# Causal mask of a transposed attention score: added by a second matmul before the exponential, or zeroed afterwards by another engine

## The edit

Two constants in bfloat16 are made once at the start: a copy of the identity and `future`, which holds -3.0e38 where the key is later than the query and 0 elsewhere. In the diagonal steps TensorE adds `identity x future` to the first 128 columns of each head's scores, in the same accumulation. POOL's zeroing and its semaphore are gone, and `pv` waits for the exps in every step.

```diff
+            done(pool.tensor_copy(ident_bf[:, :], ident[:, :]), 5)
+            done(pool.memset(future[:, :].bitcast(F32), 0.0), 6)
+            done(pool.affine_select(out=future[:, :], in_=future[:, :], compare_op=ALU.is_ge, fill=LOW, base=0,
+                                    pattern=[[1, P]], channel_multiplier=-1), 7)
...
+                diagonal = kb >= 4 * c
                 for h in (0, 1):
                     mm = pe.matmul(st[hp][:, h, 0:w], K4[:, g, 2 * hp + h, kb * P:(kb + 1) * P],
-                                   Q4[:, g, 2 * hp + h, q0:q0 + w], start=True, stop=True)
+                                   Q4[:, g, 2 * hp + h, q0:q0 + w], start=True, stop=not diagonal)
+                if diagonal:
+                    for h in (0, 1):
+                        mm = pe.matmul(st[hp][:, h, 0:P], ident_bf[:, :], future[:, :], start=False, stop=True)
                 mm.then_inc(s_st, 1)
...
-                if kb >= 4 * c:
-                    pe.wait_ge(s_diag, TB * n + kb + 1)
-                else:
-                    pe.wait_ge(s_exp, 2 * (n * NS + s) + 4)
+                pe.wait_ge(s_exp, 2 * (n * NS + s) + 4)
...
-            def mask(b, i):
-                s = i % NS
-                c, kb = STEPS[s]
-                if kb < 4 * c:
-                    return
-                pool.wait_ge(s_exp, 2 * (b * NB + i) + 4)
-                pool.sem_inc(apart["pool"], 1)
-                part = PT[:, s % 3, :, 0:P]
-                pool.affine_select(out=part, in_=part, compare_op=ALU.is_ge, fill=0.0, base=0,
-                                   pattern=[[0, GH], [1, P]], channel_multiplier=-1).then_inc(s_diag, 1)
-                pool.wait_ge(s_diag, TB * G * b + TB * (i // NS) + kb + 1)
```

More of the change, by code:

```diff
@@ L106, in project_heads @@
     X, ident, Q4, K4, Vg = keep["X"], keep["ident"], keep["Q4"], keep["K4"], keep["Vg"]
-    tri, Vone = keep["tri"], keep["Vone"]
+    tri, Vone, ident_bf, future = (keep[k] for k in ("tri", "Vone", "ident_bf", "future"))
     with ExitStack() as ctx:
@@ L150, in _ @@
                     sp.dma_start(rope[:, :, :], io["rope"]).then_inc(s_w, 16)
-            sp.wait_ge(s_c, 6)
+            sp.wait_ge(s_c, 9)
             for w, dst in enumerate((Q4, K4)):
@@ L188, in _ @@
                                     base=0, pattern=[[-1, P]], channel_multiplier=1), 4)
[L190 to L195, removed]
+            done(pool.tensor_copy(ident_bf[:, :], ident[:, :]), 5)
+            done(pool.memset(future[:, :].bitcast(F32), 0.0), 6)
+            done(pool.affine_select(out=future[:, :], in_=future[:, :], compare_op=ALU.is_ge, fill=LOW, base=0,
+                                    pattern=[[1, P]], channel_multiplier=-1), 7)
+            done(pool.memset(pads[:, :, :].bitcast(F32), 0.0), 8)
+            done(pool.memset(pads[96:99, 1, :], 1.0), 9)
+            done(pool.memset(Vone[:, 0, :, :, :], 0.0), 10)
+            done(pool.memset(Vone[:, 1, :, :, :], 0.0), 11)
+            done(pool.memset(Vone[:, :, :, :, HD:HD + 1], 1.0), 12)
             with pool.Fori(0, B // 2) as p:
@@ L369, in causal_attention @@
 def causal_attention(nc, io, keep):
-    ident, Q4, K4, Vg, Vone, tri = (keep[k] for k in ("ident", "Q4", "K4", "Vg", "Vone", "tri"))
+    ident, Q4, K4, Vg, Vone, tri, ident_bf, future = (
+        keep[k] for k in ("ident", "Q4", "K4", "Vg", "Vone", "tri", "ident_bf", "future"))
     NB = G * NS
@@ L396, in causal_attention @@
         s_st, s_exp = m.sem("scores_ready"), m.sem("exps_done")
-        s_diag = m.sem("diagonal_masked")
         s_pv = m.sem("pv_done")
@@ L660, in _ @@
             split_max(0, first=True)
-            for i in range(ST_LEAD):
-                mask(0, i)
             def body(b, last):
@@ L666, in body @@
                     g, s = i // NS, i % NS
-                    if not (last and i + ST_LEAD >= NB):
-                        mask(b, i + ST_LEAD)
                     if not (last and g == G - 1):
@@ L1877, in build @@
             keep["tri"] = a.sb("tri", [P, 4 * P])
+            keep["ident_bf"] = a.sb("ident_bf", [P, P], BF16)
+            keep["future"] = a.sb("future", [P, P], BF16)
             keep["Q4"] = a.sb("q_operands", [P, G, GH, S], BF16)
```

## What the kernel has to compute

```python
scores = jnp.einsum('bhqd,bhkd->bhqk', q, k) * scale
causal = jnp.triu(jnp.ones((S, S), dtype=bool), k=1)
scores = jnp.where(causal, -jnp.inf, scores)
attn = jax.nn.softmax(scores, axis=-1)
out = jnp.einsum('bhqk,bhkd->bhqd', attn, v)
```

## The kernel as it stood

| | before |
|---|---|
| median of 3 runs | 1478.43 us (1477.71 to 1481.07) |
| span of the profiled execution | 1479.0 us |
| stretch 300 to 430 us of it (steady attention), 130 us: PE busy | 111.83 us |
| same stretch, DVE busy | 101.07 us |
| same stretch, ACT busy | 76.95 us |
| same stretch, POOL busy | 27.29 us |
| same stretch, granted TensorE clock | 0.96 of full |

### One profiled run, no edit

One profiled execution on the slowest core, in us unless ns is written; L12 is line 12 of the kernel. 1 busy time (PEld: TensorE's weight loads), 2 busy tenths in 40 slices (PEclk: granted clock), 3 DMA queues, 4 the chain that ended last, 5 costly groups with the idle time before them and its releaser, 6 DMA issues. The chain is left out here.

```text
span 1479.0 us, 22241 instructions
## 1 busy us (share of the span) xinstructions
PE 967.5 (65%) x5483; PEld 531.9 (36%) x5531; DVE 998.4 (68%) x2720; ACT 578.4 (39%) x909; POOL 410.3 (28%) x378
## 2 busy tenths in 40 slices
PE   6505788888888899884430399055666767643891
PEld 3301222222222232221430399033455555532780
DVE  6606787868877888861872144372899999978227
ACT  2310366655655566664010155032333434321451
POOL 3430112212222211221345300620454554522001
PEclk9755699989999999997655699577787887865895
DMA  9230011111111111003503122100300000000001
GB/s 215 108 132 37 2 48 48 56 43 55 55 64 46 58 58 48 20 24 91 186 0 103 46 60 57 54 16 14 124 8 9 7 9 7 0 2 0 0 1 57
DMA packets 50323, 72.84 MB, mean 49 GB/s; under 512 B 7340, under 2 KB 35628, under 8 KB 47276
## 3 DMA queue, kind: packets, MB, share of 16 engines
q1 hardware_dynamic: 48172, 67.44, 13.8%
q0 software_dynamic: 2048, 4.20, 0.9%
HBM read 41.08 MB, written 24.38 MB: 44 GB/s over the span
## 5 line engine op out<-in xcount | busy, mean ns | idle before, releaser
L589 ACT ACTIVATE p_probs<-p_st 128x1024 f32<-128x1024 f32 (+3 forms) x384 | 301.4, 812 | 193.1 <-PE p_st L474 187.6
L489 PE MATMUL p_sq<-k_operands,q_operands 96*128 96x512 bf16 (+3 forms) x768 | 247.2, 352 | 94.8 <-DVEq L565 46.3
L556 DVE TENSOR_REDUCE p_half_max<-p_sq 128x1 f32<-128x512 f32 x256 | 170.1, 685 | 60.9 <-PE p_sq L489 60.9
L474 PE MATMUL p_st<-q_operands,k_operands 128*128 128x512 bf16 (+3 forms) x721 | 180.1, 328 | 27.5 <-ACT p_negmax L595 12.0
L489 PEld LDWEIGHTS p_sq<-k_operands,q_operands 96*128 96x128 bf16 x768 | 74.3, 98 | 334.7 <-DVE p_rowmax L561 196.9
L1463 POOL TENSOR_TENSOR p_term_pairs<-p_band_terms 128x2048 bf16<-128x2048 bf16 x32 | 139.6, 4362 | 191.2 <-DVE p_band_terms L1485 189.3
L561 DVE CUSTOM_DVE_ANT_0 p_sq<-p_sq,tri,p_half_max 128x256 f32<-128x256 f32 (+3 forms) x256 | 143.1, 559 | 63.4 <-DVE p_rowmax L561 33.7
L512 PE MATMUL p_o_ps<-p_probs,v_with_ones 128*32 128x512 f32 (+3 forms) x1536 | 165.5, 503 | 0.4 <-POOL p_probs L652 0.3
L1499 DVE CUSTOM_DVE_ANT_0 p_f<-p_factor,p_x 128x1024 f32<-128x1024 bf16 x32 | 148.8, 4650 | 5.5 <-issue 1.1
L561 DVE CUSTOM_DVE_ANT_0 p_sq<-p_sq,tri 128x128 f32<-128x128 f32 (+3 forms) x256 | 127.6, 499 | 26.1 <-PE p_sq L489 24.3
L652 POOL TENSOR_SCALAR_AFFINE_SELECT p_probs<-p_probs 128x512 f32<-128x512 f32 x128 | 81.5, 637 | 218.2 <-ACT p_probs L589 214.5
(11 more groups left out here) (197 smaller groups left out, 1404.3 us busy)
## 6 DMA issues: line engine op xcount, KB each, us to landing
q_operands<-q_parts SPq DMA_DIRECT2D x48, 192.0 KB
k_operands<-k_parts SPq DMA_DIRECT2D x48, 192.0 KB
heads_out<-p_o_sb SPq DMA_DIRECT2D x32, 256.0 KB, 2.4
w_all<-in_w SPq DMA_DIRECT2D x2, 2048.0 KB, 16.2
f_w<-in_f_w SPq DMA_DIRECT2D x2, 2048.0 KB, 9.9
q_parts<-p_split SPq DMA_DIRECT2D x4, 768.0 KB, 8.3
k_parts<-p_split SPq DMA_DIRECT2D x4, 768.0 KB, 9.9
sorted_in<-p_zeros SPq DMA_DIRECT2D x1, 2560.0 KB, 10.5
```

What stands on the lines that cost most here:

```text
L474: mm = pe.matmul(st[hp][:, h, 0:w], K4[:, g, 2 * hp + h, kb * P:(kb + 1) * P], Q4[:, g, 2 * hp + h, q0:q0 + w], start=True, stop=True)
L489: pe.matmul(sq[(4 * ms + j) % 3][:, 0:w], Q4[0:96, g, ms // 3, qb * P:(qb + 1) * P], K4[0:96, g, ms // 3, k0:k0 + w], start=True, stop=Tru ...
L556: dve.tensor_reduce(part, bank[:, 0:w], AX.X, ALU.max).then_inc(s_max, 1)
L589: act.activation(PT[:, s % 3, 2 * hp:2 * hp + 2, 0:w], st[hp][:, :, 0:w], ACT.Exp, scale=SCALE).then_inc(s_exp, 1)
```

## Expected

Attention was taken as bound by TensorE and VectorE holding each other through the three banks of the maxima. From 1478.4 us, +14 us for mask matmuls and -2 us for the mask's waits gave 1490 us, range 1479 to 1505.

## Measured

Slower: a run takes 0.52% more time than it did.

| | before | after |
|---|---|---|
| median | 1478.72 us (1477.71 to 1481.07, 4 runs) | 1486.96 us (1484.97 to 1488.02, 4 runs) |
| ratio to before | | 1.0052 (95% interval 1.0038 to 1.0067) |
| span of the profiled execution | 1479.0 us | 1486.0 us |

What follows compares the result with a forecast made beforehand.

Steps and rivals of the forecast that it cites:

- the added work: TensorE's 512 mask matmuls in attention's diagonal steps: 28 us in all, of which about +14 us reaches the kernel's time.
- the removal of POOL's mask: Taking 128 masks of 637 ns off POOL in attention: 3 us back at most, entered in the sum as 2 us.
- That POOL's mask was off the path: In attention POOL's masks run beside the rest; pv waited for them only 2.3 us and 0.3 us in the whole span.
- The price of one matmul: One more 128-column mask matmul on TensorE costs about 0.055 us with its load hidden, 0.22 us per diagonal step.
- The share that passes: In attention's diagonal steps, a little under half of TensorE's 28 us passes: narrow steps swallow it, wide ones pass it whole.
- The way to the other side: TensorE's waits for VectorE swallow all added work, and POOL's removal gains beyond recorded waits: near 1474 us; chance of faster 0.08.

## Looking back

### Why the prediction was right or wrong

The measured time, 1486.96 us, is on the forecast side and 3 us under the 1490 that was predicted. Two errors partly cancel in that: the added work was put at 14 us and cost 8.2, and the removal of POOL's mask was put at a gain of 2 us and gained nothing.

**The main cause** is TensorE's added work in the diagonal steps that have the full 512 queries. A mask matmul starts 0.055 us after the one before it, so a group's 32 take 1.8 us and all 512 take 28 us. Where a step has 512 queries, no idle time of TensorE takes them up. The two such steps of a group differ. In the second half's, TensorE has to wait for ScalarE to negate the next group's maxima; the mask matmuls ahead of that wait pass because they delay the exp in front of the negation, and those behind it pass as TensorE's own time. In the first half's, TensorE's timeline shows no wait for another engine, before or after. With the mask matmuls in these two steps of each group alone, a group grew by 0.34 us of the 0.50 us by which the change lengthens it, though they are only a quarter of the matmuls. In the six other diagonal steps alone they cost 0.17 us. Sixteen groups of 0.50 us would be 8.0 us, an estimate, of the 8.2 us measured.

**That POOL's mask was off the path** was right, and was even understated. The prediction gave its removal 2 us. With POOL's mask gone and no matmul in its place the kernel took 1477.23 us against 1477.24, and with both masks in place a steady group took 33.16 us, as with the matmuls alone. The mask had room between an exp and a `pv` that comes two steps later: `pv` had waited for it 2.6 us in the whole span.

**The price of one matmul**, 0.055 us with its load hidden, was right. The rows that it was read from give 0.05 us (0.28 us for two and 0.23 for one of another kind); in the changed kernel a pair takes 0.27 to 0.28 us against 0.22 us for one, and with every mask matmul made twice four in a row take 0.39 us. The Trainium skill's page "TensorE: Matmul & The Clock Gate", in its section "Wait — 56ns, not 53.3ns?", gives 55.6 ns between starts at 128 columns with the clock up; the trace agrees (about 55 ns, at a granted clock of 1.00). The section "Back-to-back issue gap" of the same page gives about 81 ns for a sustained stream of load and matmul pairs at 128 columns; here two or four such pairs in a row are 55 ns apart, and the measurement decides for these; no run here has a long stream of mask matmuls.

**The share that passes** is the step that failed, by its size: it was put at a little under a half (+14 us), and it was 0.29 (8.2 of 28 us). The prediction had it that narrow steps (128 or 256 queries) swallow the work and wide ones pass it whole, and it counted the steps with 384 queries as wide. Only those with 512 pass it. Each step adds 0.22 us of work. Measured from one step's `pv` to the next, the two full-width steps of a group alone lengthen their intervals by 0.22 and 0.20 us, of which 0.09 us is given back in the next one. With mask matmuls in the six other steps alone, the two with 384 queries add 0.07 us together and the two with 256 add 0.09, of 0.44 us of work each; so 384 queries behave like 256. How a narrow step swallows it can be seen in TensorE's timeline. The kernel before, a step with 256 queries:

```profile
398.12 0.23 PE L489 MATMUL p_sq<-k_operands,q_operands 96*128 96x128 bf16 x1 [0.18 <-DVE p_rowmax L561]
...
398.99 0.39 PE L489 MATMUL p_sq<-k_operands,q_operands 96*128 96x512 bf16 x1 [0.40 <-DVE p_rowmax L561]
```

and the same step in the kernel after:

```profile
401.43 0.28 PE L484 MATMUL p_st<-future,ident_bf 128*128 128x128 bf16 x2
...
401.99 0.39 PE L498 MATMUL p_sq<-k_operands,q_operands 96*128 96x512 bf16 x1 [0.29 <-DVE p_rowmax L567]
```

The idle time ahead of the maxima product shrinks from 0.40 to 0.29 us by the 0.11 us of the two mask matmuls, and the product still starts when VectorE frees its bank. With every mask matmul doubled such waits ran short: the second set cost 0.76 us per group where the first had cost 0.50 us, and in two of the narrower intervals, where the first had added 0.09 and 0.07 us, it passed whole, 0.22 us each.

**A term was missing**: the later exp, which the prediction's sum leaves out. ScalarE negates the next group's maxima behind one exp of a full-width step, and TensorE waits for that. The mask matmuls ahead of this exp delay the chain by 0.1 us per group. With the same matmuls in the full-width steps placed behind the scores a group grew by 0.23 us in place of 0.34 us, and the time from that step's first pair of scores to its second was 1.87 us, not 1.97, against 1.86 us before the change. So about 0.1 of the 0.34 us that the full-width steps cost is delay of an exp, and the other 0.23 us comes as TensorE's time. For the 0.17 us of the narrower steps no run separates the two.

**The way to the other side** (all of the work swallowed, and a gain on POOL beyond the recorded waits) fails on both halves: 0.50 us per group was not swallowed, and the kernel with neither mask gained nothing.

What stays open: with both masks the kernel took 1488.95 us, about 3.5 us more above its before than the changed kernel had above its own, with equal steady groups.

### What to carry to other kernels

Moving 637 ns masks off an engine that hardly anybody waited for gained nothing measurable here, though they took 20 us of busy time out of 130; busy time did not tell what they were worth. Work that is put on the engine which sets the pitch costs its whole time only in the steps where that engine has no idle time to give, or where the work stands ahead of something that the engine itself will wait for: read the idle time ahead of each step and not a mean over them, since here the same matmul cost 43 ns in a full-width step and 7 ns in the others. The idle time is a stock that is used up: the second dose cost half as much again as the first.

### What the hardware showed that had not been expected

Attention groups of the same kind repeat to 0.02 us within a run and over kernels that do the same work on TensorE (33.16 us with and without POOL's mask, 32.65 to 32.67 us in the two kernels without mask matmuls), while whole runs of one kernel scatter by 3 to 5 us. The distance of two stores resolved a cost of 0.17 us per group, an estimated 2.7 us in all, where the whole times of five executions gave 4.0 us; the difference is not all accounted for. The 128 masks of 637 ns on POOL, which read and write SBUF beside VectorE's reductions, slowed the groups by nothing that can be read: the group's length without them is 32.65 us, with them 32.67.
